# Newton steps of a softmax normalizer once per four units, with a quarter of a PSUM bank for each unit

## What was changed

The normalizer bank of 512 columns is used as four quarters, one for each of the four units of a key tile. The Newton step is made once per four units, in place, on all 512 columns, and the probabilities of a unit come four steps after its exponentials instead of one. The context comes five steps behind instead of two. For this there are eight buffers of exponentials instead of four; the memory comes from two tiles of the projection stage, which now share it. The place of the context in TensorE's order is kept.

```diff
-EBUF = 4
+EBUF = 8
...
-        q_parts = sb("q_parts_sb", [P, PARTS, S], BF16)
-        k_parts = sb("k_parts_sb", [P, PARTS, S], BF16)
...
-        r0 = sb("r0", [P, 2, P])
+        r0 = sb("r0", [P, QS, P])
         ex = sb("ex", [P, EBUF, 2048])
+
+        parts_room = ex[:, 4:8, :].bitcast(BF16).rearrange("p b n -> p (b n)")
+        q_parts = parts_room[:, 0:PARTS * S].rearrange("p (i n) -> p i n", i=PARTS)
+        k_parts = parts_room[:, PARTS * S:2 * PARTS * S].rearrange("p (i n) -> p i n", i=PARTS)
...
-        z_sum_of = ps_z[:, 0:P]
-        newton_of = ps_z[:, P:2 * P]
-        r_of = ps_z[:, 2 * P:3 * P]
+        def z_of(k):
+
+            return ps_z[:, P * (k % QS):P * (k % QS) + P]
...
-            def rough_reciprocal(u, par):
+            def rough_reciprocal(u, k):
 
                 act.wait_ge(s_z, u + 1)
-                wait(act, s_r, u - 1)
-                act.activation(ln_z[:, par, :], z_sum_of, ACT.Ln).then_inc(s_ln, 1)
+                act.activation(ln_z[:, k % 2, :], z_of(k), ACT.Ln).then_inc(s_ln, 1)
                 act.wait_ge(s_ln, u + 1)
-                act.activation(r0[:, par, :], ln_z[:, par, :], ACT.Exp, scale=-1.0).then_inc(s_rr, 1)
+                act.activation(r0[:, k % QS, :], ln_z[:, k % 2, :], ACT.Exp, scale=-1.0).then_inc(s_rr, 1)
...
                 if exists(u - 1):
-                    rough_reciprocal(u - 1, (j - 1) % 2)
-                if first and j == 1 and not (isinstance(qb, int) and qb == 0):
-                    context_out(u - 2, qb - 1)
+                    rough_reciprocal(u - 1, j - 1)
+                if first and j == QS and not (isinstance(qb, int) and qb == 0):
+                    context_out(u - 1 - QS, qb - 1)
...
-            def reciprocal(u, par):
-
-                dve.wait_ge(s_rr, u + 1)
-                dve.scalar_tensor_tensor(newton_of, z_sum_of, -1.0, r0[:, par, :],
-                                         ALU.mult, ALU.mult).then_inc(s_nw, 1)
-                dve.wait_ge(s_nw, u + 1)
-                dve.scalar_tensor_tensor(r_of, newton_of, 2.0, r0[:, par, :],
-                                         ALU.add, ALU.mult).then_inc(s_r, 1)
-
-            def probabilities(u, j):
-
-                r = r_of.unsqueeze(1).broadcast_to([P, H, P])
-                dve.wait_ge(s_r, u + 1)
-                e = ex[:, j % EBUF, :].rearrange("p (h n) -> p h n", n=P)
+            def reciprocals(u):
+
+                dve.wait_ge(s_rr, u + QS)
+                rough = r0[:, :, :].rearrange("p k n -> p (k n)")
+                dve.scalar_tensor_tensor(ps_z[:, :], ps_z[:, :], -1.0, rough, ALU.mult, ALU.mult
+                                         ).then_inc(s_nw, QS)
+                dve.wait_ge(s_nw, u + QS)
+                dve.scalar_tensor_tensor(ps_z[:, :], ps_z[:, :], 2.0, rough, ALU.add, ALU.mult
+                                         ).then_inc(s_r, QS)
+
+            def probabilities(u, k):
+
+                if k % QS == 0:
+                    dve.wait_ge(s_r, u + QS)
+                r = z_of(k).unsqueeze(1).broadcast_to([P, H, P])
+                e = ex[:, k % EBUF, :].rearrange("p (h n) -> p h n", n=P)
                 dve.tensor_tensor(e, e, r, ALU.mult).then_inc(s_p, 1)
...
                 if exists(u + 1):
                     max_over_heads(u + 1, (j + 1) % 2)
-                if exists(u - 1):
-                    reciprocal(u - 1, (j - 1) % 2)
-                    probabilities(u - 1, j - 1)
-                if first and j == 1 and not (isinstance(qb, int) and qb == 0):
+                if exists(u - QS):
+
+                    dve.wait_ge(s_ln, u)
+                    if j % QS == 0:
+                        reciprocals(u - QS)
+                    probabilities(u - QS, j - QS)
+                if first and j == QS and not (isinstance(qb, int) and qb == 0):
                     finish(qb - 1)
 
             blocks(dve, step)
-            reciprocal(UNITS - 1, 1)
-            probabilities(UNITS - 1, UNITS - 1)
+            reciprocals(UNITS - QS)
+            for u in range(UNITS - QS, UNITS):
+                probabilities(u, u)
             finish(NB - 1)
...
             def z_sum(u, k):
                 pe.wait_ge(s_quad, u + 1)
-                wait(pe, s_p, u)
+                wait(pe, s_p, u - QS + 1)
                 for h in range(4):
-                    ins = pe.matmul(z_sum_of, ident[:, :],
+                    ins = pe.matmul(z_of(k), ident[:, :],
                                     sum4[:, k % 2, P * h:P * h + P], start=(h == 0), stop=(h == 3))
...
-                if later and j == 2:
+                if later and j == QS + 1:
                     project(qb - 1)
...
-                if exists(u - 2):
-                    context(u - 2, j - 2, first and j == 2, qb, pair)
+                if exists(u - QS - 1):
+                    context(u - QS - 1, j - QS - 1, first and j == QS + 1, qb, pair)
```

More of the change, by code:

```diff
@@ L477, in step @@
                 if exists(u - 1):
-                    rough_reciprocal(u - 1, (j - 1) % 2)
-                if first and j == 1 and not (isinstance(qb, int) and qb == 0):
-                    context_out(u - 2, qb - 1)
+                    rough_reciprocal(u - 1, j - 1)
+                if first and j == QS and not (isinstance(qb, int) and qb == 0):
+                    context_out(u - 1 - QS, qb - 1)
             blocks(act, step)
-            rough_reciprocal(UNITS - 1, 1)
+            rough_reciprocal(UNITS - 1, UNITS - 1)
             context_out(UNITS - 1, NB - 1)
@@ L864, in step @@
                     z_sum(u - 1, j - 1)
-                if exists(u - 2):
-                    context(u - 2, j - 2, first and j == 2, qb, pair)
+                if exists(u - QS - 1):
+                    context(u - QS - 1, j - QS - 1, first and j == QS + 1, qb, pair)
             blocks(pe, step)
             z_sum(UNITS - 1, BODY - 1)
-            for n in (2, 1):
+            for n in range(QS + 1, 0, -1):
                 context(UNITS - n, BODY - n, False, NB - 1, PAIRS - 1)
```

## The computation

```python
scores = jnp.einsum('bhqd,bhkd->bhqk', Q, K) * scale
attn = jax.nn.softmax(scores, axis=1)
context = jnp.einsum('bhqk,bhkd->bhqd', attn, V)
context = context.transpose(0, 2, 1, 3).reshape(B, S, D_MODEL)
return jnp.einsum('bsd,ed->bse', context, Wo) + bo
```

## The kernel as it stood

| | |
|---|---|
| median of 3 runs | 1438.35 us (1433.14 to 1439.28) |
| the profiled execution | 1437.51 us, span 1435.7 us |
| VectorE busy | 1336.9 us, 93% |
| TensorE matmul busy | 1222.9 us, 85% |
| GpSimd busy | 999.8 us, 70% |
| ScalarE busy | 701.0 us, 49% |
| mean granted TensorE clock | 0.988 |

### One profiled run, no edit

The page is one execution under the profiler, slowest core; times in us unless marked ns, Lnnn a source line. Parts: engine busy times, 40 slices in busy tenths (PEclk is TensorE's granted clock), DMA queues, the critical chain, the costliest instruction groups (busy, mean ns, idle before and its releaser), DMA issues.

```text
span 1435.7 us, 38288 instructions
## 1 busy us (share of the span) xinstructions
PE 1222.9 (85%) x15776; PEld 823.0 (57%) x15776; DVE 1336.9 (93%) x1166; ACT 701.0 (49%) x1342; POOL 999.8 (70%) x808
## 2 busy tenths in 40 slices
PE   5998888888888888888888888888888888888886
PEld 3465555555555555555555555555555555555554
DVE  4547999999999999999998999999999999999996
ACT  2524555555555555555554555555554555555553
POOL 3506777777777777777776777777777777777774
PEclk9998999999999999999999999999999999999998
DMA  2410000000011000000011000000011000000000
GB/s 68 88 65 10 33 32 27 25 25 31 31 40 48 32 32 23 24 31 31 25 42 52 26 24 31 31 27 22 29 37 58 29 29 31 31 23 24 31 24 9
DMA packets 32979, 47.75 MB, mean 33 GB/s; under 512 B 14368, under 2 KB 18592, under 8 KB 32928
## 3 DMA queue, kind: packets, MB, share of 16 engines
q1 hardware_dynamic: 32352, 45.95, 9.3%
q10 hardware_dynamic: 576, 1.06, 0.3%
HBM read 26.03 MB, written 4.19 MB: 21 GB/s over the span
## 4 chain that ended last, share of the span: by engine, by line
PE 46%; ACT 24%; DVE 16%; issue 13%; DMA 1%; DVEq 0%; SPq 0%; ACTq 0%
PE context_bank L817 14%; ACT ex L476 13%; PE normalizers L827 13%; DVE mx L617 10%; PE scores L761 8%; ACT ex L470 8%; PE scores L791 5%; DVE ex L633 3%; ACT ex L473 2%; PE scores L743 1%; DVE normalizers L625 1%; PE scores L736 1%; DVE normalizers L622 1%; DMA x_sb<-x 1%; PE context_bank L725 1%
## 5 line engine op out<-in xcount | busy, mean ns | idle before, releaser
L633 DVE TENSOR_TENSOR ex<-ex,normalizers 128x2048 f32<-128x2048 f32 x256 | 585.3, 2286 | 8.8
L617 DVE TENSOR_REDUCE mx<-scores 128x128 bf16<-128x2048 f32 x256 | 584.5, 2283 | 7.9 <-PE scores L761 7.9
L385 POOL TENSOR_TENSOR hid<-ex 128x512 f32<-128x512 f32 x256 | 325.9, 1273 | 362.1 <-ACT ex L473 335.1
L761 PE MATMUL scores<-q_st,k_st 72*128 72x128 bf16 x4096 | 363.0, 222 | 174.7 <-ACT ex L476 139.4
L761 PEld LDWEIGHTS scores<-q_st,k_st 72*128 72x128 bf16 x4096 | 233.0, 98 | 386.3 <-ACT ex L470 137.3
L393 POOL TENSOR_TENSOR hid<-hid 128x512 f32<-128x512 f32 x256 | 326.6, 1276 | 20.1
L388 POOL TENSOR_TENSOR hid<-ex 128x512 f32<-128x512 f32 x256 | 324.3, 1267 | 0.0
L827 PE MATMUL normalizers<-hid,ident 128*128 128x128 f32 x2048 | 288.5, 284 | 5.1 <-DVE ex L633 5.1
L452 ACT ACTIVATE ln_z<-normalizers 128x128 f32<-128x128 f32 x256 | 71.1, 278 | 448.3 <-PE normalizers L827 448.3
L817 PE MATMUL context_bank<-ex,v_st 128*32 128x128 f32 x8192 | 278.4, 277 | 2.7 <-DVE ex L633 2.7
L791 PE MATMUL scores<-mx,neg_ident 128*128 128x512 bf16 x1024 | 267.8, 384 | 6.5 <-issue 3.0
(11 more groups left out here) (114 smaller groups left out, 271.4 us busy)
## 6 DMA issues: line engine op xcount, KB each, us to landing
k_st<-k_parts SPq DMA_DIRECT2D x64, 288.0 KB
v_st<-v_pad SPq DMA_DIRECT2D x64, 256.0 KB, 2.4
q_st<-q_parts SPq DMA_DIRECT2D x48, 96.0 KB
k_parts<-k_parts_sb SPq DMA_DIRECT2D x12, 128.0 KB, 2.2
q_parts<-q_parts_sb SPq DMA_DIRECT2D x12, 128.0 KB, 2.2
x_sb<-x SPq DMA_DIRECT2D x4, 256.0 KB, 5.9
out<-hid SPq DMA_DIRECT2D x4, 256.0 KB, 2.4
w_sb<-w ACTq DMA_DIRECT2D x1, 640.0 KB, 7.7
```

Source lines behind the costliest of these rows:

```text
L385: pool.tensor_tensor(sum2[:, j % 2, 0, :], e[:, 1024:1536], e[:, 1536:2048], ALU.add).then_inc(s_pair, 1)
L617: dve.tensor_reduce(mx[:, par, :], all_heads(par), AX.X, ALU.max).then_inc(s_m, 1)
L633: dve.tensor_tensor(e, e, r, ALU.mult).then_inc(s_p, 1)
L761: ins = pe.matmul(dst[:, P * i:P * i + P], k_st[:, (k // QS) % 2, 4 * g + i, :], q_st[:, k % QS, 4 * g + i, :], start=(i == 0), stop=True, ...
```

## On the chip

The edit cost 6.7% of the run time.

The changed kernel took 1533.08 us (median of 4 runs, 1532.06 to 1537.42) against 1438.57 us: a ratio of 1.067, with an interval of 1.064 to 1.071. It is slower by 94.5 us, where 17 us were forecast. The profiled execution took 1532.06 us, its span is 1530.3 us, and the mean granted TensorE clock fell from 0.988 to 0.965.

The account below looks back on a forecast made before the run. VectorE and the loop through TensorE and ScalarE were both taken as nearly full. 1438 us plus 12 for 64 groups and 6 at the end gave 1456 us; the prediction was 1455 us, range 1438 to 1482.

Parts of the forecast that it names:

- loop through TensorE and ScalarE: Per unit, from shift to next shift: idles 0.24 us for the maximum, so needs 4.82 us by itself.
- VectorE's four units: VectorE's work per four units: one 512-column Newton pair of about 1.46 us replaces four, 19.1 instead of 20.2 us.
- the second next shift: Shift two units after that of the step with the Newton pair: its maximum ends at 10.78 us, against 10.12 before.
- the two light steps: The other two units of each four: run at TensorE's pace, 9.64 us together, making four units 20.42 instead of 20.24.
- Three more units of probabilities at the end: Kernel end: three more units of probabilities behind the last Newton pair, 6.9 us, entered as 6 us in the sum.
- The way out on the other side: TensorE's loop shorter without the wait, say 4.55 us: 19.9 us per four units, about 1422 us; faster by over 0.5%: chance 0.17.

## Afterwards

### Why the prediction had the direction right and the size wrong

The kernel got slower by 94.5 us (1438.57 to 1533.08 us), where 17 us were forecast, for two reasons that were each undone alone and together. The main one: the Newton steps of four units, gathered into one step of VectorE, lengthen that step, the heavy one, from 5.06 to 5.93 us (about 7.1 us in the 14 of 56 where TensorE's clock was halved), and the other three, the light ones, give almost nothing back, since the loop through TensorE and ScalarE takes 4.99 us by itself. Making the Newton pair for each unit again took the kernel to 1479.60 us, 53.5 us less. The second: the key and query transfers stand in one queue behind a transfer that waits for contexts, and these now come three units later. Asking for the keys first, with the Newton pair kept gathered, gave 1509.49 us, 23.6 us less. Both together gave 1442.61 us, 90.5 us less; the parts alone add up to only 77.1 us, so each cause hides 13.4 us of the other. The greater of the two is the gathered Newton pair in either order of undoing them (53.5 or 66.9 us, against 23.6 or 37.0 us).

Point by point:

- VectorE's four units were to need 19.1 instead of 20.2 us. Right in kind: two instructions on 512 columns took 700 ns each, 1.54 us with the gaps, where 1.46 was forecast. VectorE had less to do and idled more.
- From the shift ahead of the heavy step, the second next shift was to come at 10.78 us. Nearly right: 697.45 to 708.37 us in the changed kernel's timeline, or 5.00 + 5.93 = 10.93 us by the medians. The mechanism held as told: wait for the rough reciprocal, Newton pair, probabilities, maximum, shift. A second wait, which the forecast left out, ends at almost the same moment: the normalizer sum of the next unit goes into the very quarter that VectorE has just read for the probabilities, and may start only then. TensorE idled 0.71 us for that, then had its sum and its context to do; its context weight loads ended at 708.13 us and the maximum at 708.31, ahead of the shift at 708.37. Where the clock was halved, this second wait decided: the maximum had ended at 293.18 us, and the shift came at 294.23, behind the context matmuls. By the kernel's code this wait guards a quarter that is used again, so separate banks for the quarters would not remove it; that was not tried. The Trainium skill says of the bank ("PSUM — Partial Sum Buffer", section "PSUM bank collisions raise a hardware error") that two engines may not be on one bank and quadrant of partitions at once, whichever columns they touch, so that semaphores must guard by bank. The changed kernel keeps to that rule with another wait, of VectorE for the newest unit's logarithm before the probabilities of a unit in another quarter: 35.7 us of idle time in the changed kernel. With both causes undone and that wait still in place the kernel took 1442.61 us.
- The loop through TensorE and ScalarE was said to idle 0.24 us waiting for the maximum, and so to need 4.82 us by itself. **This is the step that failed.** With the Newton steps left out of the kernel before, so that VectorE waited 0.44 us per unit, the loop took 4.99 us and the kernel 1426.61 us, 10.2 us less than before, where 4.82 us would have given 61 us less. 0.20 us of the 0.24 are there without any wait for the maximum; the true slack was 0.07 us in the steps that VectorE set, and 0.04 us per unit over the whole kernel (10.2 us over 256). The chain of waits of the kernel before, followed back from its last instruction, ran from 680 to 720 us through TensorE's context matmuls into the shift without a gap, and never through VectorE. Those were the rows to believe (start, duration, engine, line):

```profile
704.89 0.62 PE scores L761 x8
705.51 0.97 PE normalizers L827 x8
706.49 1.01 PE context_bank L817 x32
707.50 0.38 PE scores L791
```

The true loop makes the two light steps 5.07 + 4.99 us instead of 9.64. With it and the 0.15 us of the point above, four units take 20.99 us, not 20.42; against 20.24 that is 0.75 us, 48 us over 64 groups instead of 12.
- Late staging was not in the forecast at all: a term left at nothing, which measured about 28 us at the block borders (a block is 64 units) and 23.6 us when it was undone alone. The forecast looked at compute engines alone. The diff moves the context from two to five steps behind, and every wait for the context count moves with it: the transfer of values waits for it, and keys, queries and the store stand behind in the same queue. TensorE idled up to 3.6 us for keys and 2.7 to 4.1 us for queries at the borders; before the change it waited for neither.
- TensorE's clock was not in the forecast either. 14 of the 56 heavy steps inside the blocks have a stretch with a granted clock of 0.50 to 0.53, the 1.2 GHz level, and take about 1.2 us more than the others, together about 16 us. Ahead of each, TensorE's matmuls had idled 0.62 or 0.71 us for the probabilities, which in the kernel before they do only in its first steps and its last two. With the Newton pair per unit, none of these steps has one; with only the staging put right, 16 still do. The Trainium skill tells of the two levels and of a fall to the lower one after idle time ("TensorE: Matmul & The Clock Gate", section "What's actually happening"); the trace agrees on the two levels and has idle time ahead of these falls, though of 0.62 or 0.71 us only. All 56 heavy steps have that gap, and in some stretches every fourth one loses the clock (the steps from 202, 288 and 373 us, 85.4 us apart); why those and not the rest stays open.
- Three more units of probabilities at the end were to cost 6 us. About right: the end grew by 4.2 us.
- The way out on the other side, light steps of 4.55 us, needed the same slack, which did not exist.

So of the 77.5 us between forecast and measurement, about 35 come from the 56 groups of four units inside the blocks: they cost about 45 us without the halved clock, where 0.18 us each, or 10 us, were forecast, and most of the difference is the loop without slack (0.42 of 0.57 us per group). About 28 come from the block borders, where nearly all is late staging (3.1 us remain with the keys asked for early), and 16 from the clock. These three make 79 us, and small terms take the rest back. That the time came out slower, as forecast, is owed to the heavy step, which the forecast had right within 0.15 us.

The split inside the heavy step stays open as well: the width of the Newton pair and the wait for the newest unit's rough reciprocal (0.54 us idle) were removed together and not tried apart.

### What to carry to other kernels

Gathering small work of one engine into one larger instruction saves its fixed cost but makes one step long. Here, where scores for only one unit fit ahead, the long step was paid in full and the short ones gave back no more than the other loop's slack. Measure that slack by taking work out of the engine thought to be the limit, or look for it in the chain of waits; idle time of one queue before an instruction, with a releaser's name on it, was only an upper bound here (0.24 us against 0.07). When a change delays a step, follow every semaphore that counts it, the transfer queue's own first, since whatever stands behind it in that queue comes late too.

### What the runs showed of the hardware

The cost of a short gap was more than the gap. TensorE's matmuls idled 0.62 or 0.71 us in each heavy step of the changed kernel, and in 14 of 56 cases the granted clock was 0.50 to 0.53 behind the gap, which added about 1.2 us: in one of them the 32 context matmuls took 1.94 us instead of 1.08. Why those 14 and not the other 42 is open.

The inferred releaser changed while the idle time hardly did. It was 0.24 us "for the maximum" while VectorE set the period, and 0.20 us "issue" once the Newton steps were left out; the period fell by 0.07 us, from 5.06 to 4.99 us.
